# A new issue order for all five engines of a four-layer kernel, and fewer idle-time matmuls in its prologue

### Which function is being tuned?

```python
x = L0_attn_hidden_states                      # (4, 512, 256) float32
x = _layernorm(x + _L0_attn_ref(x, ...))       # 4 heads, keys 32 wide, values 64 wide
x = _layernorm(x + _L0_ffn_ref(x, ...))        # router, top 2 of 8 experts of 128, shared of 256
x = _layernorm(x + _L1_attn_ref(x, ...))       # 8 heads of 64, state 128, 4 taps, rms norm
x = _layernorm(x + _L1_ffn_ref(x, ...))        # silu(gate) * up, hidden 1024
return x
...
# inside the attention: what the prologue has to reach
gk = jax.nn.log_sigmoid(x @ Wgk1 @ Wgk2 + bgk2) / 16.0
gc = jnp.cumsum(gkc, axis=-2)
q_g = qi * jnp.exp(gi) * scale
k_g = ki * jnp.exp(-gi)
A = jnp.einsum('bhid,bhjd->bhij', q_g, k_g) * tri
```

### Which lines change?

The lists of calls of all engines are put in another order (about a thousand moved lines in all). `stay_awake` calls go from 1 + 12 + 10 + 7 to 1 + 4 + 2. Two numbers of `BETWEEN`, which say how many planes of the unit before have to be through before a unit's transposes may write their bank, go down by one. On the DMA queue the SSD weights are asked for one unit earlier. No arithmetic changes, and no other function does. The parts of the diff from each engine's list that stand first, and all that is no move of a call (of the lists of POOL, and of the rest, nothing is shown):

```diff
--- before.py
+++ after.py
@@ -457,8 +457,8 @@
             unit_weights(2)
             unit_weights(3)
             unit_weights(4)
+            load_ssd()
             unit_weights(5)
-            load_ssd()
             unit_weights(6)
             load_ssd_out()
             unit_weights(7)
...
@@ -1203,680 +1203,680 @@
                 act.activation(w_mlp[0][:, cols], w_mlp[2][:, cols], ACT.Copy).then_inc(mlp_hi, 1)
 
             split_x(0)
+            experts_hi(0, 0)
             gate_abs(0)
             gate_exp(0)
+            values_out(0, 0)
             gate_log(0)
-            experts_hi(0, 0)
-            values_out(0, 0)
+            experts_hi(0, 1)
+            values_out(0, 1)
             decays(0)
-            values_out(0, 1)
+            values_out(0, 2)
+            all_queries_hi(0)
             gates(0, 0)
-            all_queries_hi(0)
-            values_out(0, 2)
...
@@ -2277,351 +2277,351 @@
             keys_lo(0)
             masked(0, 0)
             split_x(1)
-            new_state(0, 0)
             gated(0, 0)
-            masked(0, 1)
             mean_squares(0, 0)
             queries_hi(0, 2)
-            queries_hi(0, 3)
+            masked(0, 1)
+            new_state(0, 0)
             gate_min(1)
-            new_state(0, 1)
+            masked(0, 2)
             mean_squares(0, 1)
             gated(0, 1)
-            masked(0, 2)
+            new_state(0, 1)
             outputs_lo(0, 0)
             gate_sums(1)
+            mean_squares(0, 2)
+            gated(0, 2)
             outputs_lo(0, 1)
             residual(0, 0)
...
@@ -2990,7 +2990,7 @@
             for c in range(DC):
                 last = pe.matmul(ps[:, 0, c * P:(c + 1) * P], wgk1T[:, c * P:(c + 1) * P], wgk2, start=True, stop=True)
             last.then_inc(wgk_ps, 1)
-            stay_awake(12)
+            stay_awake(4)
             pe.wait_ge(w_scaled, 1)
             pe.wait_ge(w_lo, 1)
             pe.wait_ge(consts, 13)
@@ -3091,7 +3091,7 @@
                                         (wo[0][:, cols], wo[1][:, cols]), c == 0, c == V // P - 1)
                 last.then_inc(y_ps.sem, 1)
 
-            BETWEEN = (10, 9, 7, 7, 8, 7, 8, 7)
+            BETWEEN = (10, 8, 7, 7, 8, 7, 8, 6)
 
             def unit_x(b, half):
 
@@ -3340,613 +3340,612 @@
 
             project_gates(0)
             values_gates(0, 0)
+            values_gates(0, 1)
             project_queries(0)
-            stay_awake(10)
-            values_gates(0, 1)
-            stay_awake(7)
             values_gates(0, 2)
+            stay_awake(2)
             project_keys(0)
             values_gates(0, 3)
             products(0, 0)
-            keys(0, 0)
-            new_state(0, 0)
             outputs(0, 0)
             products(0, 1)
+            keys(0, 0)
             project_gates(1)
+            new_state(0, 0)
+            values_gates(1, 0)
+            products(0, 2)
             keys(0, 1)
             outputs(0, 1)
             new_state(0, 1)
-            values_gates(1, 0)
+            values_gates(1, 1)
             outputs_by_features(0, 0)
-            products(0, 2)
+            outputs(0, 2)
             project_queries(1)
-            outputs(0, 2)
             outputs_by_features(0, 1)
-            values_gates(1, 1)
             projected(0, 0)
-            products(0, 3)
+            values_gates(1, 2)
             keys(0, 2)
...
@@ -3956,8 +3955,8 @@
             mlp_down(3, 0, 5)
             mlp_down(3, 0, 6)
             mlp_up(3, 1, 0)
+            mlp_down(3, 0, 7)
             mlp_up(3, 1, 1)
-            mlp_down(3, 0, 7)
             mlp_up(3, 1, 2)
             mlp_down(3, 1, 0)
             mlp_up(3, 1, 3)

```

More of the change, by code:

```diff
@@ L763, in _ @@
             weighted(3, 1, 5)
-            ssd_spread(0, 0, 1)
-            unit_norm(3, 0)
             weighted(3, 1, 6)
             weighted(3, 1, 7)
+            ssd_spread(0, 1, 0)
             weighted(3, 1, 8)
-            skipped(0, 0)
[L770 to L776, removed]
+            ssd_spread(0, 1, 1)
+            unit_norm(3, 0)
+            weighted(3, 1, 9)
+            values(0, 0)
+            decayed_values(0, 0)
+            ssd_spread(0, 2, 1)
+            values(0, 1)
+            skipped(0, 0)
             decayed_values(0, 1)
             ssd_spread(0, 2, 0)
-            decayed_state(0, 1)
-            rms(0, 0)
             skipped(0, 1)
             ssd_spread(0, 3, 0)
+            values(0, 2)
+            decayed_state(0, 1)
+            decayed_values(0, 2)
+            ssd_spread(0, 3, 1)
+            weights_lo(0, 0)
+            rms(0, 0)
+            ssd_spread(1, 0, 0)
             unit_norm(3, 1)
-            ssd_spread(0, 3, 1)
-            values(0, 2)
-            decayed_values(0, 2)
+            decayed_state(0, 2)
+            rms(0, 1)
             skipped(0, 2)
[L788 to L791, removed]
             ssd_spread(1, 0, 1)
             ssd_norm(0, 0)
+            skipped(0, 3)
+            ssd_norm(0, 1)
             values(0, 3)
-            ssd_norm(0, 1)
-            weights_lo(0, 0)
+            ssd_spread(1, 1, 1)
+            values(1, 0)
+            ssd_spread(1, 1, 0)
+            decayed_values(1, 0)
+            skipped(1, 0)
+            rms(0, 2)
             weights_lo(0, 1)
@@ L848, in _ @@
[L848 to L851, removed]
+            values(2, 2)
+            rms(2, 0)
+            decayed_values(2, 2)
+            skipped(2, 2)
+            ssd_spread(2, 3, 0)
+            ssd_norm(1, 3)
+            ssd_spread(2, 3, 1)
+            decayed_state(2, 1)
+            mlp_unit_norm(0, 1)
+            decayed_state(2, 2)
+            rms(2, 1)
             ssd_norm(2, 0)
             values(2, 3)
-            rms(2, 1)
@@ L1241, in _ @@
[L1241 to L1244, removed]
+            experts_hi(0, 3)
+            values_out(1, 1)
+            squares(0, 2)
+            outputs_hi(0, 1)
+            decays(1)
+            values_out(1, 2)
+            normalized(0, 0)
+            keys_to_tokens(0, 2)
+            normalized(0, 1)
+            values_out(1, 3)
+            unit_x_hi(0, 0)
+            decayed_queries(0, 3)
             split_x(2)
+            gate(0, 0, 0)
@@ L1262, in _ @@
             decayed_queries(1, 1)
             hidden_hi(0, 0, 1)
+            values_out(2, 0)
+            keys_hi(1)
             gate(0, 0, 2)
-            gates(1, 0)
[L1266 to L1271, removed]
+            keys_to_tokens(1, 0)
+            all_queries_hi(1)
+            unit_weights(0, 0)
+            gate_abs(2)
+            squares(0, 3)
+            gate_exp(2)
@@ L1272, in _ @@
+            values_out(2, 1)
+            gate(0, 0, 3)
+            gate_log(2)
+            gate(0, 0, 4)
+            hidden_hi(0, 0, 2)
+            decayed_queries(1, 2)
+            normalized(0, 2)
+            gates(1, 0)
             hidden_hi(0, 0, 3)
             outputs_hi(0, 3)
+            squares(1, 0)
             gate(0, 0, 5)
-            gates(1, 1)
[L1276 to L1280, removed]
@@ L1281, in _ @@
-            gate(0, 0, 7)
-            outputs_hi(1, 0)
+            values_out(2, 2)
+            hidden_hi(0, 0, 4)
+            gate(0, 0, 6)
+            gate(0, 0, 7)
+            hidden_hi(0, 0, 5)
+            hidden_hi(0, 0, 6)
+            normalized(0, 3)
+            unit_x_hi(0, 1)
+            hidden_hi(0, 0, 7)
+            squares(1, 1)
+            outputs_hi(1, 0)
+            gates(1, 1)
+            gates(2, 0)
+            logits(0, 1)
+            gate(0, 0, 8)
             decays(2)
-            gate(0, 0, 8)
@@ L1300, in _ @@
             all_queries_hi(2)
             gate(0, 1, 1)
+            keys_hi(2)
             hidden_hi(0, 1, 1)
+            normalized(1, 0)
             gate(0, 1, 2)
+            split_x(3)
             outputs_hi(1, 1)
-            keys_hi(2)
             squares(1, 2)
             gate(0, 1, 3)
-            split_x(3)
             hidden_hi(0, 1, 2)
-            gates(2, 0)
-            decayed_queries(1, 3)
+            values_out(2, 3)
+            keys_to_tokens(1, 2)
+            decayed_keys(2)
@@ L1312, in _ @@
             gate(0, 1, 4)
             hidden_hi(0, 1, 3)
+            gate(0, 1, 5)
             hidden_hi(0, 1, 4)
-            gate(0, 1, 5)
-            keys_to_tokens(1, 2)
-            normalized(1, 0)
+            outputs_hi(1, 2)
+            decayed_queries(1, 3)
+            gate(0, 1, 6)
+            hidden_hi(0, 1, 5)
             normalized(1, 1)
-            hidden_hi(0, 1, 5)
-            gate(0, 1, 6)
+            squares(1, 3)
+            gates(2, 1)
             unit_x_hi(1, 0)
+            gate(0, 1, 7)
@@ L1353, in _ @@
+            gate(0, 1, 9)
+            outputs_hi(1, 3)
+            hidden_hi(0, 1, 8)
+            hidden_hi(0, 1, 9)
+            gate_abs(3)
+            gate(1, 0, 0)
+            unit_ratio(1, 0)
+            gate_exp(3)
+            hidden_hi(1, 0, 0)
+            gate(1, 0, 1)
```

(294 more changed lines are left out.)

1861 lines of the change are left out of this document (855 added, 1006 removed).

### What did one profiled run look like?

The page is one execution under the profiler, slowest core; times in us unless marked ns, Lnnn a source line. Parts: engine busy times, 40 slices in busy tenths (PEclk is TensorE's granted clock), DMA queues, the critical chain, the costliest instruction groups (busy, mean ns, idle before and its releaser), DMA issues.

```text
span 661.6 us, 13290 instructions
## 1 busy us (share of the span) xinstructions
PE 622.5 (94%) x4404; PEld 566.8 (86%) x4404; DVE 462.3 (70%) x1075; ACT 438.0 (66%) x841; POOL 322.4 (49%) x387
## 2 busy tenths in 40 slices
PE   6788899999999999989997999999999999999994
PEld 5676799999998999978886778998999899999994
DVE  3587777766867575675879887877758775666652
ACT  3796765586555454558777975978698877747452
POOL 1567552543544525241568696665555535663120
PEclk9897899999999999999999999999999999999998
DMA  8620201001010112111022000000000000000000
GB/s 269 225 35 1 97 0 65 2 1 65 1 65 2 64 41 106 65 34 65 0 93 100 1 1 2 1 1 17 1 1 1 18 17 1 17 1 1 18 33 17
DMA packets 12738, 25.63 MB, mean 39 GB/s; under 512 B 4256, under 2 KB 9728, under 8 KB 11392
## 3 DMA queue, kind: packets, MB, share of 16 engines
q1 hardware_dynamic: 12304, 24.76, 10.7%
q10 hardware_dynamic: 368, 0.03, 0.0%
HBM read 22.62 MB, written 2.16 MB: 37 GB/s over the span
## 4 chain that ended last, share of the span: by engine, by line
PE 83%; DVE 9%; issue 3%; ACT 3%; DMA 1%; POOL 0%; ACTq 0%; DVEq 0%; POOLq 0%
PE gla_ps L77 17%; PE gla_ps L78 16%; PE gla_ps L79 16%; PE gla_ps L3158 8%; PE gla_ps L3337 7%; PE gla_ps L3271 3%; PE gla_ps L3053 2%; PE gla_ps L3280 1%; PE gla_ps L3261 1%; DVE ssd_cv L2143 1%; DVE gla_cum L1948 1%; PE gla_ps L3254 1%; PE gla_ps L3286 1%; PE gla_ps L3068 1%; PE gla_ps L3255 1%
## 5 line engine op out<-in xcount | busy, mean ns | idle before, releaser
L554 POOL TENSOR_TENSOR moe_hf<-moe_hf,moe_spread 128x256 f32<-128x256 f32 x64 | 50.6, 793 | 104.8 <-DVE moe_hf L2079 71.3
L77 PE MATMUL gla_ps<-x_hi,w_moe_hi 128*128 128x256 f32 x320 | 93.8, 293 | 4.6 <-issue 4.2
L78 PE MATMUL gla_ps<-x_lo,w_moe_hi 128*128 128x256 f32 x320 | 89.7, 280 | 0.0
L79 PE MATMUL gla_ps<-x_hi,w_moe_lo 128*128 128x256 f32 x320 | 89.7, 280 | 0.0
L77 PE MATMUL gla_ps<-mlp_x_hi,w_mlp_hi 128*128 128x256 f32 x256 | 76.1, 297 | 0.3 <-issue 0.2
L78 PE MATMUL gla_ps<-mlp_x_lo,w_mlp_hi 128*128 128x256 f32 x256 | 72.3, 282 | 0.0
L79 PE MATMUL gla_ps<-mlp_x_hi,w_mlp_lo 128*128 128x256 f32 x256 | 72.2, 282 | 0.0
L1061 ACT ACTIVATE moe_hs<-gla_ps 128x256 f32<-128x256 f32 x80 | 30.6, 383 | 58.3 <-PE gla_ps L79 57.7
L77 PEld LDWEIGHTS gla_ps<-x_hi,w_moe_hi 128*128 128x128 f32 x320 | 60.3, 188 | 9.6 <-issue 8.1
L2079 DVE TENSOR_TENSOR moe_hf<-gla_ps,moe_hs 128x256 f32<-128x256 f32 x80 | 33.9, 424 | 42.4 <-ACT moe_hs L1061 40.7
L78 PEld LDWEIGHTS gla_ps<-x_lo,w_moe_hi 128*128 128x128 f32 x320 | 60.4, 189 | 0.7
(11 more groups left out here) (297 smaller groups left out, 2110.3 us busy)
## 6 DMA issues: line engine op xcount, KB each, us to landing
moe_spread<-kept SPq DMA_DIRECT2D x8, 1024.0 KB, 4.6
w_moe_raw<-in_w_moe SPq DMA_DIRECT2D x4, 960.0 KB, 7.5
w_mlp_raw<-in_w_mlp SPq DMA_DIRECT2D x1, 3072.0 KB, 10.8
gla_xT<-in_xT SPq DMA_DIRECT2D x4, 512.0 KB, 4.1
x_tokens<-in_x SPq DMA_DIRECT2D x1, 2048.0 KB, 16.0
out_x<-moe_acc SPq DMA_DIRECT2D x8, 256.0 KB, 2.1
w_ssd_raw<-in_w_ssd SPq DMA_DIRECT2D x1, 1288.0 KB, 7.3
w_ssd_out_raw<-in_w_ssd_out SPq DMA_DIRECT2D x1, 512.0 KB, 4.0
```

The source lines that it names most:

```text
L77: pe.matmul(out, a[0], b[0], start=start, stop=False)
L78: pe.matmul(out, a[0], b[1], start=False, stop=False)
L79: return pe.matmul(out, a[1], b[0], start=False, stop=stop)
L554: pool.tensor_tensor(hf[:, j % 2, :], hf[:, j % 2, :], spread[:, j - SHARED, :], ALU.mult).then_inc(hw_p.sem, 1)
```

### How fast was the old version?

| | us |
|---|---|
| median of 3 runs | 662.11 (661.27 to 663.06) |
| the profiled execution's own time | 663.62 |
| its span in the profile | 661.6 |
| PE (TensorE matmul) busy | 622.5 (94%) |
| DVE (VectorE) busy | 462.3 (70%) |
| ACT (ScalarE) busy | 438.0 (66%) |
| POOL (GpSimd) busy | 322.4 (49%) |
| PE share of the chain that ended last | 83% |

### What happened to the run time?

Run time went down by 0.88%.

The kernel after takes 656.47 us (median of 3 runs, 655.95 to 656.54), the kernel before 662.11 us: a ratio of 0.9912 with a 95% interval of 0.9889 to 0.9935, about 5.8 us less. Gains and losses in us are worked out here from such ratios, times 662.11 us; the plain difference of two medians can be off from them by up to 0.9 us (here it is 5.6 us).

A forecast was written before the change was run, and what follows sets the result against it. PE was taken to bound the kernel, busy for 622.5 of 661.6 us, with only idle time and low-clock stretches to win. The terms summed to 6 us, less 1 for new waits, giving 657 us, range 649 to 665.5.

The forecast's parts named there:

- The time, 657 us, and the way, faster: Whole kernel: 657 us predicted, range 649 to 665.5, with a chance of 0.62 for faster by over 0.3%.
- The wait of 3.1 us on VectorE and the slow matmuls behind it: First 80 us: PE's longest wait, with a stretch at granted clock 0.50 behind it; 1 us counted as gain.
- 2 us from the two stretches between 200 and 400 us: Later stretches, 200 to 300 and 300 to 400 us: 2 us of their 12.5 us idle time won.
- 1 us from the shorter second call of ones: Ahead of the first projections: 16 of 24 matmuls go, at most 3.6 us; 1 us counted, as projections run slower.
- the ones removed behind it only filled waits: Behind the second call of ones: the other removed ones times ones filled waits of PE.
- The keys' projection 2 us earlier, through the order of the value tiles: Value tiles now ahead of a 2.6 us PE wait: keys' projection, begun at 28.54 us, about 2 us earlier.
- The way to the other side: Prologue: slower clock, a new 3 us wait, 2 us of slow matmuls, no later gain: 667 us; slower's chance 0.22.
- less 1 for new waits: Places where the old order had no waits: 1 us taken off the sum of 6 us.

### Why was the prediction right, and where its sum was not?

**The main cause.** The kernel became 5.8 us faster mostly because GpSimd's splits of the expert weights (subtractions that make the low parts) were moved away from VectorE's running sums for the gates, which are on the way to results that TensorE waits for. In the old order with only the splits moved (one call on GpSimd, four on ScalarE that make the high parts for them) the kernel took 657.92 us, a ratio of 0.9932 (0.9907 to 0.9957), so 4.5 us of it. In the new order with one GpSimd split put back it took 659.96 us: VectorE's four scans went from 1.80 to 4.23 us and TensorE's wait from 0.4 to 3.2 us. The interval of the first ratio and that of the whole change (0.9889 to 0.9935) overlap, so for the other 1.3 us nothing is claimed.

- *The time, 657 us, and the way, faster.* Measured were 656.47 us. The premise held: TensorE bounds the kernel, and only its idle time and its slow matmuls could be won.
- *The wait of 3.1 us on VectorE and the slow matmuls behind it, counted as 1 us.* This was the term that was mis-sized. The wait fell to 0.4 us and the granted clock from 52 to 56 us rose from 0.50 to 1.00; putting one split back brought back a wait of 3.2 us and a clock of 0.59, and cost about 3 us. The prediction looked only at what TensorE waited for, and not at why VectorE was late: two of its scans took 1.6 to 1.7 us each there, with a GpSimd split beside them, and 0.42 us where nothing on GpSimd ran.
- *2 us from the two stretches between 200 and 400 us.* Those stretches did lose 2.5 us of idle time, but 2.7 us of new idle time came up between 400 and 560 us. The lead was 6.7 us at 80 us, 10.3 at 400 and 7.2 at 640: no net gain that stands clear of the differences between single profiles. Waits were traded for others, and here almost fully.
- *1 us from the shorter second call of ones (idle-time matmuls), which ended ahead of the first projection.* At most half of it was there to win, and it was not won. In the kernel before the ones held the first projection back by some 0.5 us; without them it starts 2.08 us behind VectorE's low parts of the weights, because 14 semaphore increments stand in TensorE's queue in between. Its first twelve matmuls then ran 0.43 us apart instead of 0.23. With all the removed ones together gone from the old order the kernel took 664.43 us, a ratio of 1.0025 (1.0004 to 1.0046), so they cost 1.7 us; the second call was not tested apart. That the ones removed behind it only filled waits held: a wait of 3.7 us stood in their place.
- *The keys' projection 2 us earlier, through the order of the value tiles.* It came 1.25 us earlier (27.29 instead of 28.54 us); a wait of 1.6 us for the queries on VectorE was left.
- *The way to the other side, fewer ones and then a slow clock with a new wait.* The slow clock came, in the first projections alone, and its cost was small against the 5.8 us.

So the forecast of 5 us (a sum of 6, less 1 for new waits) came out near the measured 5.8 us with one large term too small and three others too large. That the time was met so closely is in part luck: the errors cancelled.

What stays open: how much the new order of the last nine tenths is worth, and with it the two numbers of `BETWEEN` and the earlier request for the SSD weights, which no run changed alone. Joining the new start to the old rest at 75 or 125 us gave 659.99 and 661.13 us, but the lead went at the join each time.

### What carries over to other kernels?

When TensorE waits for VectorE, look at the length of VectorE's instructions there, not only at their order. Here the same scan took 0.42 us alone and 0.7 to 1.7 us only with GpSimd beside it, and moving one GpSimd call was worth about half of a whole reordering. Before a GpSimd block is moved, see what VectorE does at its new place: put one tile's outputs later instead of one earlier, the same split gave no gain (663.2 us), because it met the routing, VectorE's choice of experts, and TensorE waited 6.0 us there. Idle-time matmuls that seem to cost time may only fill it; taken out alone they cost 1.7 us. And where a wait is put down to "issue", look at the engine's own queue: here 14 semaphore increments took 2 us of it.

### What did the runs show of the hardware?

- A VectorE instruction beside GpSimd's subtractions can be stretched where its inputs come from SBUF alone. The scan of 128x128 took 424 ns at best and 1,677 ns beside a split in the kernel before; a step on 128x16 elements (L2044) took 165 ns at best and 1,187 ns beside a split in the kernel after. One with an input in PSUM was not: the masking of 128x512 products (L1981) took 681 and 683 ns in the two places where it ran beside splits in the kernel after, and 677 to 692 ns in the other fourteen. The splits suffer little: 5.14 us for three beside the scans, 4.58 us without them. In this the trace agrees with the Trainium skill, page "SBUF — State Buffer", section "SBUF: two separate sides", which says that the two engines share one pair of ports, that a VectorE instruction needs it with two SBUF inputs (against a GpSimd one that reads SBUF) or in a two-port mode, and that whoever starts first holds it for its whole instruction. The stretch of a 0.17 us step to about 1.2 us fits that: a GpSimd split instruction takes about 1.55 us.
- In seven of the eight profiles TensorE's first projection started 2.05 to 2.08 us behind the VectorE step for which its queue waits, with 8 ones ahead of it or with 24; the 14 semaphore increments in between start 0.15 us apart. In the kernel before, where the ones ran longest, it was 2.60 us. No run moved the increments; by these numbers up to 2 us could be won at that place (an estimate).
